# Cutting the last groups of a graph-attention and expert kernel to the rows that they have

### Which function is being tuned?

```python
def gat_layer(x, W, a_src, a_dst, bias, src, dst, heads, out_c, concat):
    h = (x @ W).reshape(n, heads, out_c)
    al_s = jnp.einsum('nhc,hc->nh', h, a_src)
    al_d = jnp.einsum('nhc,hc->nh', h, a_dst)
    e = jax.nn.leaky_relu(al_s[src] + al_d[dst], NEG_SLOPE)
    m = jax.ops.segment_max(e, dst, num_segments=n)
    ex = jnp.exp(e - m[dst])
    z = jax.ops.segment_sum(ex, dst, num_segments=n)
    alpha = ex / (z[dst] + 1e-16)
    out = jax.ops.segment_sum(h[src] * alpha[:, :, None], dst, num_segments=n)
    return out + bias                       # heads joined, or their mean

h = elu(gat_layer(layernorm(x), W1, ..., heads=8, out_c=96))
x = x + gat_layer(h, W2, ..., heads=1, out_c=768)
xf = layernorm(x)
combine = ...                               # weights of the best 2 of 8 experts
hid = gelu(einsum('nd,edh->enh', xf, w1) + b1)
x = x + einsum('ne,end->nd', combine, einsum('enh,ehd->end', hid, w2) + b2)
```

### Which lines change?

The written-out last groups of the first layer and of the expert stage take only the rows that they have. In the first layer the products, the logits, the softmax, the scans and the ELU of the last group run over 392 columns; its transposes, output rows and stores keep four tiles. In the expert stage the last group has three tiles: the 20th group starts at node N - 384, its products, GELU, scaling and splitting run over 384 columns, its router over 384, and it has six output units and three stores in place of eight and four. The gather, the sum and the normalisation's statistics keep four tiles. The positions for that group are read by two loads in place of one. The diff, cut to its core (the other lines of softmax, ELU, GELU and splitting are cut in the same way):

```diff
+LAST_E = E - (E // GE) * GE
+LAST_T = -(-(N - (NG - 1) * GE) // P)
+
+def edges_in(g):
+    return LAST_E if isinstance(g, int) and g == EG - 1 else GE
+
+def tiles_in(g):
+    return LAST_T if isinstance(g, int) and g == NG - 1 else TG
...
-            sp.dma_start(s["pnode"][:, (NG - 1) * TG:NG * TG],
-                         d["node_pos"][N - GE:N, :].rearrange("(t p) o -> p (t o)", p=P), allow_slow_non_contiguous=True).then_inc(s_pn, 16)
+            sp.dma_start(s["pnode"][:, (NG - 1) * TG:(NG - 1) * TG + LAST_T],
+                         d["node_pos"][N - LAST_T * P:N, :].rearrange("(t p) o -> p (t o)", p=P),
+                         allow_slow_non_contiguous=True).then_inc(s_pn, 16)
+            sp.dma_start(s["pnode"][:, (NG - 1) * TG + LAST_T:NG * TG],
+                         d["node_pos"][N - GE:N - LAST_T * P, :].rearrange("(t p) o -> p (t o)", p=P),
+                         allow_slow_non_contiguous=True).then_inc(s_pn, 16)
...
-            sp.wait_ge(s_pn, 32)
+            sp.wait_ge(s_pn, 48)
...
             def scan_chunk(g, w, m):
...
-                dve.tensor_tensor(msg[:], H[m % 2][:], ab[:, w, 1, :], ALU.mult).then_inc(msg_done, 1)
+                dve.tensor_tensor(msg[:, 0:n], H[m % 2][:, 0:n], ab[:, w, 1, 0:n], ALU.mult).then_inc(msg_done, 1)
...
-                dve.tensor_tensor_scan(agg[:, m, :], ab[:, w, 0, :], msg[:], agg[:, m, GE - 1:GE],
+                dve.tensor_tensor_scan(agg[:, m, 0:n], ab[:, w, 0, 0:n], msg[:, 0:n], agg[:, m, GE - 1:GE],
                                        ALU.mult, ALU.add).then_inc(agg_done, 1)
...
             def logits(G, W):
...
-                    passes(LG[0:HEADS, :], lambda i: s["v1"][:, i, kk, :], lambda i: xt[:, W, i, kk, :], kk == 0, False)
+                    passes(LG[0:HEADS, 0:n], lambda i: s["v1"][:, i, kk, :], lambda i: xt[:, W, i, kk, 0:n], kk == 0, False)
...
             def products(g, w, m, part):
...
-                    mm = passes(H[m % 2][:], lambda i: s["w1s"][:, i, kk, m * P:(m + 1) * P],
-                                lambda i: xt[:, w, i, kk, :], kk == 0, kk == KC - 1)
+                    mm = passes(H[m % 2][:, 0:n], lambda i: s["w1s"][:, i, kk, m * P:(m + 1) * P],
+                                lambda i: xt[:, w, i, kk, 0:n], kk == 0, kk == KC - 1)
...
             if isinstance(g, int) and g == NG - 1:
-                return bass.ds(N - GE + t * P, P)
+                return bass.ds(N - LAST_T * P + t * P if t < LAST_T else N - GE, P)
...
-                for t in range(TG):
+                for t in range(tiles_in(g)):
                     sp.wait_ge(row_out, 8 * g + 2 * t + 2)
...
             def router(G, W):
-                pe.wait_ge(lo_out, 8 * G + 8)
+                n = tiles_in(G) * P
+                pe.wait_ge(lo_out, 8 * G + 2 * tiles_in(G))
...
             def hidden(g, w, m, part):
+                n = tiles_in(g) * P
...
-                        mm = pe.matmul(H[(w + m) % 2][:], s["f1"][:, x, kk, m * P:(m + 1) * P], xt[:, w, y, kk, :],
+                        mm = pe.matmul(H[(w + m) % 2][:, 0:n], s["f1"][:, x, kk, m * P:(m + 1) * P], xt[:, w, y, kk, 0:n],
                                        start=kk == 0 and i == 0, stop=kk == KC - 1 and i == 2, skip_group_check=True)
...
-                for u in range(8):
+                for u in range(2 * tiles_in(g)):
                     unit(g, u, range(FC - 1, FC) if u < 3 else range(FC))
-                    if not last and u < 5:
+                    if not last and 3 + u < 2 * tiles_in(g + 1):
                         turn(g + 1, 3 + u)
```

More of the change, by code:

```diff
@@ L916, in logit_copy @@
                 wait(act, ab_ex, 2 * G)
-                act.activation(logit, LG[0:HEADS, :], ACT.Copy).then_inc(e_out, 1)
+                act.activation(logit[:, 0:edges_in(G)], LG[0:HEADS, 0:edges_in(G)], ACT.Copy).then_inc(e_out, 1)
             def exps(G):
                 act.wait_ge(shifted, G + 1)
-                act.activation(expo[:], expo[:], ACT.Exp).then_inc(exp_done, 1)
+                act.activation(expo[:, :, 0:edges_in(G)], expo[:, :, 0:edges_in(G)], ACT.Exp).then_inc(exp_done, 1)
             def ab_copy(g, w):
@@ L925, in ab_copy @@
                 act.wait_ge(ab_ex, 2 * g + 1)
-                act.activation(ab[:, w, 0, :], EX[:], ACT.Copy).then_inc(ab_out, 1)
+                act.activation(ab[:, w, 0, 0:edges_in(g)], EX[:, 0:edges_in(g)], ACT.Copy).then_inc(ab_out, 1)
                 act.wait_ge(ab_ex, 2 * g + 2)
-                act.activation(ab[:, w, 1, :], LG[:], ACT.Copy).then_inc(ab_out, 1)
+                act.activation(ab[:, w, 1, 0:edges_in(g)], LG[:, 0:edges_in(g)], ACT.Copy).then_inc(ab_out, 1)
             def elu(g, m):
@@ L933, in elu @@
                 wait(act, tail_done, c - 2)
-                act.activation(g1[:, m % 3, :], agg[:, m, :], ACT.Relu, bias=negb[:, m:m + 1], scale=-1.0).then_inc(neg_done, 1)
+                n = edges_in(g)
+                act.activation(g1[:, m % 3, 0:n], agg[:, m, 0:n], ACT.Relu, bias=negb[:, m:m + 1], scale=-1.0).then_inc(neg_done, 1)
                 act.wait_ge(neg_done, c + 1)
-                act.activation(g1[:, m % 3, :], g1[:, m % 3, :], ACT.Exp, scale=-1.0).then_inc(elu_done, 1)
+                act.activation(g1[:, m % 3, 0:n], g1[:, m % 3, 0:n], ACT.Exp, scale=-1.0).then_inc(elu_done, 1)
             def rows_copy(g, m):
@@ L1031, in softmax_max @@
             def softmax_max(G, W):
+                n = edges_in(G)
+                logits, shifts, top = expo[:, 1, 0:n], expo[:, 0, 0:n], run_max[:, 1:n + 1]
                 dve.wait_ge(mask_in, 16 * G + 16)
                 dve.wait_ge(e_out, G + 1)
-                dve.scalar_tensor_tensor(logit, logit, SLOPE, logit, ALU.mult, ALU.max).then_inc(chain_done, 1)
+                dve.scalar_tensor_tensor(logits, logits, SLOPE, logits, ALU.mult, ALU.max).then_inc(chain_done, 1)
                 dve.wait_ge(chain_done, STEPS * G + 1)
-                dve.tensor_tensor_scan(run_max[:, 1:GE + 1], mask[:], logit, run_max[:, 0:1],
-                                       ALU.min, ALU.max).then_inc(chain_done, 1)
+                dve.tensor_tensor_scan(top, mask[:, 0:n], logits, run_max[:, 0:1], ALU.min, ALU.max).then_inc(chain_done, 1)
@@ L1038, in softmax_max @@
                 dve.wait_ge(chain_done, STEPS * G + 2)
-                dve.tensor_tensor(expo[:, 1, :], logit, run_max[:, 1:GE + 1], ALU.subtract)
-                dve.tensor_tensor(expo[:, 0, :], run_max[:, 0:GE], run_max[:, 1:GE + 1], ALU.subtract).then_inc(chain_done, 1)
+                dve.tensor_tensor(logits, logits, top, ALU.subtract)
+                dve.tensor_tensor(shifts, run_max[:, 0:n], top, ALU.subtract).then_inc(chain_done, 1)
                 dve.wait_ge(chain_done, STEPS * G + 3)
-                dve.tensor_tensor(expo[:, 0, :], expo[:, 0, :], mask[:], ALU.min).then_inc(shifted, 1)
+                dve.tensor_tensor(shifts, shifts, mask[:, 0:n], ALU.min).then_inc(shifted, 1)
@@ L1043, in softmax_max @@
                 dve.tensor_copy(run_max[:, 0:1], run_max[:, GE:GE + 1]).then_inc(chain_done, 1)
             def softmax_sum(G):
+                n = edges_in(G)
                 dve.wait_ge(exp_done, G + 1)
                 dve.wait_ge(chain_done, STEPS * G + 4)
-                dve.tensor_tensor_scan(run_sum[:, 1:GE + 1], expo[:, 0, :], expo[:, 1, :], run_sum[:, 0:1],
+                dve.tensor_tensor_scan(run_sum[:, 1:n + 1], expo[:, 0, 0:n], expo[:, 1, 0:n], run_sum[:, 0:1],
                                        ALU.mult, ALU.add).then_inc(chain_done, 1)
@@ L1050, in softmax_sum @@
                 dve.wait_ge(chain_done, STEPS * G + 5)
-                dve.tensor_scalar(rcp, run_sum[:, 1:GE + 1], 1e-16, None, ALU.add)
-                dve.tensor_tensor(expo[:, 0, :], expo[:, 0, :], run_sum[:, 0:GE], ALU.mult).then_inc(chain_done, 1)
+                dve.tensor_scalar(rcp[:, 0:n], run_sum[:, 1:n + 1], 1e-16, None, ALU.add)
+                dve.tensor_tensor(expo[:, 0, 0:n], expo[:, 0, 0:n], run_sum[:, 0:n], ALU.mult).then_inc(chain_done, 1)
             def softmax_divide(G):
+                n = edges_in(G)
@@ L1055, in softmax_divide @@
                 dve.wait_ge(chain_done, STEPS * G + 6)
                 dve.tensor_copy(run_sum[:, 0:1], run_sum[:, GE:GE + 1])
-                dve.reciprocal(rcp, rcp).then_inc(rz, 1)
+                dve.reciprocal(rcp[:, 0:n], rcp[:, 0:n]).then_inc(rz, 1)
                 dve.wait_ge(rz, G + 1)
-                dve.tensor_tensor(expo[:], expo[:], rcp.unsqueeze(1).broadcast_to([HEADS, 2, GE]),
+                dve.tensor_tensor(expo[:, :, 0:n], expo[:, :, 0:n], rcp[:, 0:n].unsqueeze(1).broadcast_to([HEADS, 2, n]),
@@ L1079, in join @@
                 dve.wait_ge(elu_done, c + 1)
-                dve.scalar_tensor_tensor(g1[:, m % 3, :], agg[:, m, :], bp1[:, m:m + 1], g1[:, m % 3, :], ALU.add,
+                n = edges_in(g)
```

(35 more changed lines are left out.)

### Where does the old version spend its time?

The page is one execution under the profiler, slowest core; times in us unless marked ns, Lnnn a source line. Parts: engine busy times, 40 slices in busy tenths (PEclk is TensorE's granted clock), DMA queues, the critical chain, the costliest instruction groups (busy, mean ns, idle before and its releaser), DMA issues. The chain is left out here.

```text
span 1792.6 us, 25949 instructions
## 1 busy us (share of the span) xinstructions
PE 1594.0 (89%) x8452; PEld 1296.9 (72%) x8452; DVE 1083.9 (60%) x2311; ACT 651.6 (36%) x1116; POOL 700.3 (39%) x807
## 2 busy tenths in 40 slices
PE   8778367999999993799899975999999999999999
PEld 4333246777777783588889974888888888888887
DVE  5573258777777662565575625656656655666663
ACT  4455234544444431233223203323433432342341
POOL 5133368655566203143223004344344334334430
PEclk9889588999999996799999996999999999999999
DMA  9424102322222513123223123453354344335331
GB/s 265 95 82 124 46 11 66 105 72 71 72 71 72 89 42 98 56 80 103 101 79 105 72 88 109 130 182 111 114 166 141 113 142 167 105 124 179 118 106 71
DMA packets 100146, 185.59 MB, mean 104 GB/s; under 512 B 28112, under 2 KB 59138, under 8 KB 99956
## 3 DMA queue, kind: packets, MB, share of 16 engines
q1 hardware_dynamic: 78964, 105.87, 18.1%
q0 software_dynamic: 21120, 78.93, 15.6%
HBM read 121.54 MB, written 63.21 MB: 103 GB/s over the span
## 5 line engine op out<-in xcount | busy, mean ns | idle before, releaser
L1972 PE MATMUL f_p_row<-w1s,f_hs 128*128 128x384 f32 x1440 | 289.0, 340 | 0.0
L1134 PE MATMUL a_p_h<-a_xt,w1s 128*128 128x512 f32 x1080 | 281.2, 411 | 0.0
L1531 PE MATMUL b_p_row<-w2s,b_xt 128*128 128x384 f32 x1440 | 274.5, 347 | 0.0
L1956 PE MATMUL f_p_h<-f_xt,w1s 128*128 128x512 f32 x1080 | 266.6, 398 | 0.0
L1531 PEld LDWEIGHTS b_p_row<-w2s,b_xt 128*128 128x128 f32 x1440 | 258.3, 195 | 6.5 <-issue 6.1
L1972 PEld LDWEIGHTS f_p_row<-w1s,f_hs 128*128 128x128 f32 x1440 | 254.1, 188 | 0.4 <-DVE f_hs L1863 0.3
L1134 PEld LDWEIGHTS a_p_h<-a_xt,w1s 128*128 128x128 f32 x1080 | 204.9, 196 | 43.2 <-issue 2.2
L1956 PEld LDWEIGHTS f_p_h<-f_xt,w1s 128*128 128x128 f32 x1080 | 200.6, 189 | 45.9 <-issue 0.3
L1682 POOL DMA_INDIRECT wraw<-layer,f_stage x80 | 86.3, 1079 | 224.7 <-PE f_p_t L1920 222.1
L1807 DVE TENSOR_TENSOR f_xt<-f_p_t,f_xt 128x384 fp32r<-128x384 f32 x160 | 88.5, 553 | 114.6 <-ACT f_xt L1720 114.3
L1694 POOL TENSOR_TENSOR f_x<-f_x,wraw 128x768 f32<-128x768 f32 x76 | 138.9, 1839 | 23.2 <-DMA f_x<-in_x_dram 22.9
(11 more groups left out here) (304 smaller groups left out, 2616.6 us busy)
## 6 DMA issues: line engine op xcount, KB each, us to landing
f_x<-in_x_dram SPq DMA_DIRECT2D x80, 384.0 KB, 5.4
out_dram<-f_res SPq DMA_DIRECT2D x80, 384.0 KB, 5.8
layer<-b_rows SPq DMA_DIRECT2D x40, 384.0 KB, 2.4
layer<-a_rows SPq DMA_DIRECT2D x50, 256.0 KB, 3.2
layer<-a_rows SPq DMA_DIRECT2D x10, 260.0 KB, 3.1
o_key<-in_dst_dram SPq DMA_DIRECT2D x1, 2500.0 KB, 15.4
o_both<-in_L_gnn_W_dram SPq DMA_DIRECT2D x6, 384.0 KB, 5.6
wraw<-in_L_gnn_W_dram SPq DMA_DIRECT2D x8, 288.0 KB, 28.2
```

What stands on the lines that cost most here:

```text
L1134: mm = pe.matmul(out, lhs(x), rhs(y), start=start and i == 0, stop=stop and i == 2, skip_group_check=True)
L1531: mm = pe.matmul(ROW[u % 4][:, 0:HALF], xt[:, w, x, kk, t * P:(t + 1) * P], w2s[:, y, kk, h * HALF:(h + 1) * HALF], start=kk == 0 and i == ...
L1956: mm = pe.matmul(H[(w + m) % 2][:], s["f1"][:, x, kk, m * P:(m + 1) * P], xt[:, w, y, kk, :], start=kk == 0 and i == 0, stop=kk == KC - 1 ...
L1972: mm = pe.matmul(ROW[u % 3][:, 0:HALF], hs[:, x, m, t * P:(t + 1) * P], s["f2"][:, y, m, cols], start=False, stop=m == FC - 1 and i == 2, ...
```

### How fast was the old version?

| | |
|---|---|
| time, median of 3 runs (range) | 1795.15 us (1794.32 to 1796.78) |
| profiled execution: its time, its span | 1794.35 us, 1792.6 us |
| TensorE matmul busy | 1594.0 us, 89% |
| TensorE weight load busy | 1296.9 us, 72% |
| VectorE busy | 1083.9 us, 60% |
| ScalarE busy | 651.6 us, 36% |
| GpSimd busy | 700.3 us, 39% |
| mean granted TensorE clock | 0.938 |
| first layer's products, 128x512, x1080 | 281.2 us busy |
| experts' hidden products, 128x512, x1080 | 266.6 us busy |
| experts' output products, 128x384, x1440 | 289.0 us busy |

### What did the forecast say?

TensorE was taken to set the pace in both last groups: 6.8 us from the first layer plus 7.5 from the expert stage made 14.3, less small losses for a load and waits, giving 1781.5 us, range 1777.5 to 1786.5.

### What happened to the run time?

Change in run time: -1.0%.

The kernel with the change took 1776.83 us (median of 5 runs, 1775.62 to 1784.04), the kernel before 1795.15 us (median of 5 runs, 1792.92 to 1798.39): a ratio of 0.9899, with a 95% interval of 0.9876 to 0.9922, or 18.3 us less (14.0 to 22.3).

A forecast was written before the change was run, and what follows sets the result against it.

The forecast's parts named there:

- the sum that gave the forecast: Last groups of both stages: 6.8 us from the first layer and 7.5 from the expert stage, together 14.3 us saved.
- the first layer's products: First layer's last group: 108 products, each 120 columns shorter at 0.046 us, save 5.0 us.
- the logits: First layer's last group: 18 logit products, at the same price as the other products, save 0.8 us.
- the experts' hidden products: Expert stage's last group: 54 hidden products, each 128 columns shorter at 0.049 us, save 2.6 us.
- the work behind the last product: First layer's end: scan, ELU and join shrink by about a quarter, put at 1 us saved.
- What bounds the kernel there: Both last groups: TensorE sets the pace, vector work fits beside it; time cut from its stream comes off almost whole.
- The price of a column: TensorE matmuls, read from the expert stage: 128 columns are worth 0.049 us, 120 columns 0.046 us.
- The deduction: Against the saving: second load of positions in the first stage, under 1 us if waited for, and new last-group waits.
- Two output units: Expert stage's last group: two of eight output units go, 1.76 us each, saving 3.5 us.
- the turns: Expert stage: two turns of 0.43 us, with twelve router products at 0.049, save 1.4 us.
- The range: Whole kernel's time: between 1777.5 and 1786.5 us, around a forecast of 1781.5 us.
- The rival: Last group and second layer's start: some 20 us of half-speed spells, kernel at about 1801 us; slower given 0.02.

### Why the prediction had the mechanism right, and the sum and the range wrong

**The step that failed** is the sum that gave the forecast. It took 13.65 us off the kernel, and the two last groups gave 15.5. Its matmul terms were too small: by 0.5 us in the first layer's products, 0.4 in the logits, 0.4 in the spread of the attention weights, which it left out, and 0.4 in the experts' hidden products. Of the 0.65 us that it took back for a second load and for new waits, 0.1 at most were lost. Only the work behind the last product had been put too high, at 1 us where 0.3 came. The other 2.8 us of the measured 18.3 lie outside the cut groups; the sum has no term for them.

**The main cause.** The kernel became faster because TensorE, whose stream sets the pace in both last groups, has less to stream there. From the spread matmul of the first layer's ninth group (it hands the heads' attention weights to their channels) to the end of the layer the change took 7.4 us (82.09 to 74.68), and from the 19th expert group's gating weights to the last output unit 8.1 us (51.43 to 43.37). Both numbers came back within 0.3 us in every other trace with the same cut, from runs of each cut alone and of the change again. This is 15.5 of the 18.3 us measured.

**What bounds the kernel there** was right: the forecast was that TensorE sets the pace, and that the time taken from its stream comes off the end almost whole. For the first layer experiments show it. With only the matmuls of its last group cut, the stretch took 73.25 us, 6.4 less than the uncut group in an execution that also lacked the spell of lower clock in the products (79.65), and the kernel was 5.7 us faster (3.4 to 7.9). With only the vector and scalar work cut, the stretch fell by 0.1 us. For the expert stage no run cuts the two apart; there the claim rests on the trace of before. In its stretches (busy us of TensorE, its weight loads, VectorE, ScalarE and GpSimd, then the granted clock) TensorE is shown busy throughout, and VectorE for half of the time at most:

```profile
1750.00:1760.00 10.00, 10.00 (x58) 8.55 (x57) 3.73 (x8) 0.98 (x2) 0.00 (x0) 1.00 0.35 140
1760.00:1770.00 10.00, 10.00 (x49) 7.76 (x47) 3.11 (x25) 1.48 (x3) 0.00 (x0) 1.00 0.05 18
1770.00:1780.00 10.00, 10.00 (x51) 8.80 (x51) 4.95 (x8) 3.73 (x6) 0.00 (x0) 1.00 0.00 0
```

**The remaining 2.8 us** cannot be told from the scatter between executions. The kernel before, in the 34 runs timed beside the change, beside each of its two cuts and beside the split load, took 1788.1 to 1803.9 us (19 more, beside the two runs that split the first layer's cut, 1789.3 to 1798.8); the change, in 11 runs, 1773.4 to 1784.8. The means differ by 17.1 us, with an uncertainty of 2.8 (twice the root of the two squared standard errors), which holds 15.5. By traces, the second layer, which the diff leaves alone, took 372.4 to 379.0 us in eight executions. The two executions of the changed kernel that were traced differ by 9 us, and their cut stretches by 0.2. Splitting the load of positions, alone, gave a ratio of 0.9986 (0.9964 to 1.0007). A part of the scatter goes with TensorE's granted clock: of 48 runs of the kernel before with a clock on record, the 19 with a mean of 0.934 or less took 1797.0 us on average, the 10 with 0.937 or more 1791.9. But the mean over these 48 runs and over the 11 of the change is the same 0.935, so the clock does not account for the 2.8. Whether the change has an effect of 1 or 2 us beyond its cut groups stays open.

**The price of a column was read too low.** The forecast took 0.049 us for 128 columns, from nine weight loads of 2.04 us and nine of 1.60, each divided by nine. But the duration of the first row ends with its last load, not where the next instruction starts; from start to start the nine at 512 columns take 1774.08 - 1772.00 = 2.08 us, 0.231 each, and the same nine at 384 columns, after the change, 1758.84 - 1757.22 = 1.62, 0.180 each. In the first layer 120 columns were worth 0.234 - 0.183 = 0.051 us, where 0.046 had been forecast: 5.5 us for the 108 products in place of 5.0. The 54 hidden products gave 3.0 in place of 2.6: 45 of them with what lies between took 11.43 us before and 8.78 after, and the last nine with their wait 2.58 and 2.19. The Trainium skill, in "TensorE: Matmul & The Clock Gate", section "Wait — 56ns, not 53.3ns?", gives N / 2.4 GHz and about 2.5 ns from start to start for back-to-back matmuls of N columns at full clock. By that rule 120 columns would be 50 ns, an estimate from the page, and the trace agrees with its 51; but the rule makes 215.7 ns of 512 columns, where these float32r products, each with weights of its own, stand at 231 to 234.

**Small terms.** The logits gave 1.2 us in place of 0.8: 1.0 in the 18 products and 0.2 in the eight short matmuls behind them, which the sum had left out. The spread of the weights, left out too, gave 0.4. The chain behind the last product had been put at 1 us and gave 0.3. Lines of the timeline show why; VectorE's last ELU step, ScalarE's copy of the rows before it and TensorE's last tail (the two-column matmuls that, with four transposes, turn a finished chunk into rows), before:

```profile
686.04 0.69 ACT L942 ACTIVATE a_rows<-a_p_ro,a_consts 128x512 f32<-128x512 f32 x1
686.11 0.75 DVE L1080 SCALAR_TENSOR_TENSOR a_g<-a_agg,a_bp,a_g 128x512 f32<-128x512 f32 x1 [1.45 <-ACT a_g L936]
686.92 1.87 PE L1170 MATMUL a_p_as<-v,a_g 128*128 128x2 f32 x8 [0.92 <-DVE a_g L1080]
```

and after:

```profile
676.48 0.63 DVE L1102 SCALAR_TENSOR_TENSOR a_g<-a_agg,a_bp,a_g 128x392 f32<-128x392 f32 x1 [1.25 <-ACT a_g L953]
676.85 0.69 ACT L959 ACTIVATE a_rows<-a_p_ro,a_consts 128x512 f32<-128x512 f32 x1 [0.41 <-PE a_p_ro L1201]
677.69 1.84 PE L1196 MATMUL a_p_as<-v,a_g 128*128 128x2 f32 x8 [0.87 <-ACT a_rows L959]
```

Before, the tail waited for VectorE; now VectorE is done at 677.11, and the tail waits for ScalarE's copy of the rows, still of full width, until 677.54. The chain lost 0.8 us on one engine, and a wait that had been hidden just behind it took 0.5 back.

**The deduction.** The sum came to 14.3 us and the forecast to 13.65; the 0.65 us between them stood for the second load of positions and for new waits, and were hardly needed: in the two traces the first layer's first product started at 223.31 us before and 223.26 after, and the first output unit's wait for the split hidden rows is 0.38 us in place of 0.30. Two output units gave 3.6 us, the turns (transposes of the next group's rows) and the router 1.4, as forecast (3.5 and 1.4). The end behind the last unit, with the final store, kept its length: 3.74 us before, 3.72 after.

**The range** had room for the sum's error of 1.8 us (13.65 against 15.5), but not for the 2.8 us beyond it: it ended 4 us below the forecast, and the measured 1776.83 lies 4.7 below. The three runs known then lay within 2.5 us; 34 runs of the same kernel spread over 15.8. That the median fell outside the range and not inside cannot be told from chance: it lies 0.7 us outside, while the interval of the saving is 14.0 to 22.3 us, and six further runs of the same kernel had a median of 1778.0, inside the range.

**The rival**, more half-speed spells of TensorE in the shorter work and at the start of the second layer, and about 20 us lost, did not come. The change has the same two spells in the first layer's last group in both its traces as the kernel before, one in the products behind the spread matmuls and one in the last tail. The second layer starts at a clock of 0.50 before and after, and has 0.92 and 0.91 over its whole length. What the two spells cost is read from the unchanged group in an execution without them: 1.6 us in the products (5.80 us in place of 4.22) and 0.8 in the tail (1.73 in place of 0.92).

### What carries over to other kernels?

Padding in the last group of these stages cost what the bounding engine streamed for it. Price it from start to start, at the form that will run (here 0.051 us for 120 columns of a product, 1.77 us for a unit), and expect little of the other engines' work beyond what ends the chain. Compare the stretch between two marks of the trace around the edit rather than whole spans: here such stretches repeated to 0.3 us while whole executions of one kernel differed by 9. Read the granted clock of the stretch beside it, for one uncut group took 82.09 us and, without two spells of lower clock, 79.65. And set a range by the scatter of many runs, since three runs can lie closer together than the next five.

### What did the runs show of the hardware that had not been expected?

TensorE's granted clock fell to 0.50, the lower of its two levels (1.2 of 2.4 GHz), for one spell in the first layer's last group although the engine is shown busy for all of the 10 us (0.83 over them before, 0.85 after). It fell in or right behind the tail that follows the spread matmuls, where two-column matmuls and transposes run; the other tails between products, without a spread ahead of them, brought no fall. In the execution with only the expert stage cut the same work ran at 1.00, and so it did, with shorter matmuls, where only the first layer's matmuls were cut.

The groups before it, from the third on, show the same. Two neighbouring ones, from spread to spread, in the trace before:

```profile
476.57 1.12 PE L1150 MATMUL a_p_ex<-a_expo,headmap 8*128 8x512 f32 x2
...
520.75 1.12 PE L1150 MATMUL a_p_ex<-a_expo,headmap 8*128 8x512 f32 x2
...
563.38 1.12 PE L1150 MATMUL a_p_ex<-a_expo,headmap 8*128 8x512 f32 x2
```

The same code took 44.18 us at a granted clock of 0.96, then 42.63 at 1.00, again 1.6 us for a spell; TensorE is shown busy throughout both. In six of the eight traced executions exactly one such group ran at 1.00, not always the same one; in the other two none did, and one of these is the slow execution of the changed kernel. So these spells are a part of what makes executions of one kernel differ. What decides which group is spared was not tried.
